# Attention, router and expert tiles on one core: keys between the query weight's low parts, the router fold in three pieces, weights' low parts one group behind

**Trace summary.** How to read it: one execution, slowest core, us unless ns; L and a number is a source line. 1 busy time by engine, 2 the same in 40 slices (tenths; PEclk the granted TensorE clock), 3 DMA queues, 4 the chain that set the end, 5 groups by cost and what they waited for, 6 DMA issues and landing times.

```text
span 1538.2 us, 43726 instructions
## 1 busy us (share of the span) xinstructions
PE 1408.2 (92%) x15435; PEld 925.1 (60%) x15435; DVE 1085.1 (71%) x2235; ACT 954.6 (62%) x1997; POOL 587.5 (38%) x573
## 2 busy tenths in 40 slices
PE   1646799999999999999999999999999999999767
PEld 0425456666666666666666666666666666666433
DVE  7876467777777777777777777777777777776443
ACT  3356866756666666666676666666666666666520
POOL 1123744434444434434434343434443434442320
PEclk9877999999999999999999999999999999999878
DMA  9434588878777788778877777778887877788641
GB/s 361 174 83 94 112 167 183 189 176 201 185 187 174 172 184 192 177 174 191 202 180 185 175 172 187 181 185 183 191 196 182 184 173 175 185 171 176 140 107 42
DMA packets 575513, 267.23 MB, mean 174 GB/s; under 512 B 511819, under 2 KB 552907, under 8 KB 573676
## 3 DMA queue, kind: packets, MB, share of 16 engines
q1 hardware_dynamic: 575468, 266.64, 74.4%
HBM read 91.17 MB, written 33.55 MB: 81 GB/s over the span
## 4 chain that ended last, share of the span: by engine, by line
PE 70%; DVE 10%; ACT 7%; issue 4%; DMA 4%; SPq 3%; POOL 1%; ACTq 0%; DVEq 0%; POOLq 0%
PE lin L520 43%; PE lin L535 16%; ACT wkv_raw L1216 3%; PE scores L624 3%; DMA pt<-wkv_raw 3%; SPq L414 2%; DVE amax L714 2%; PE pv L640 1%; PE pv L642 1%; PE pv L641 1%; DVE score_max L865 1%; DVE z_l L855 1%; PE turn L511 1%; DMA wkv_raw<-on_l 1%; DVE wq_space L746 1%
## 5 line engine op out<-in xcount | busy, mean ns | idle before, releaser
L1375 POOL TENSOR_TENSOR wkv_raw<-wkv_raw 128x512 f16<-128x512 f32 x256 | 296.7, 1159 | 717.3 <-ACT wkv_raw L1202 717.3
L1216 ACT ACTIVATE wkv_raw<-scores,exp_bias,exp_scale 128x128 f32<-128x128 f32 x1024 | 385.7, 457 | 23.9
L520 PE MATMUL lin<-wo_space,wkv_raw 128*128 128x512 f16 x1536 | 374.2, 384 | 15.2 <-DMA wkv_raw<-on_l 15.0
L535 PE MATMUL lin<-xt_h,wq_space 128*128 128x128 f16 x4096 | 381.0, 221 | 1.3 <-DVE wq_space L746 1.3
L535 PE MATMUL lin<-xt_l,wq_space 128*128 128x128 f16 x2048 | 367.1, 221 | 0.0
L535 PEld LDWEIGHTS lin<-xt_h,wq_space 128*128 128x128 f16 x4096 | 318.1, 99 | 8.3 <-issue 1.4
L1211 ACT ACTIVATE exp_bias<-score_max,exp_minus 128x4 f32<-128x4 f32 x256 | 75.6, 295 | 325.9 <-DVE score_max L865 300.4
L865 DVE TENSOR_REDUCE score_max<-scores 128x4 f32<-128x512 f32 x256 | 175.3, 685 | 112.7 <-PE scores L624 112.1
L520 PEld LDWEIGHTS lin<-wo_space,wkv_raw 128*128 128x128 f16 x1536 | 140.0, 98 | 157.5 <-DMA wkv_raw<-on_l 16.1
L535 PEld LDWEIGHTS lin<-xt_l,wq_space 128*128 128x128 f16 x2048 | 202.6, 99 | 0.0
L520 PE MATMUL lin<-a_space 128*128 128x512 f16 x768 | 188.8, 383 | 3.3 <-DMA a_space<-x_l 2.2
(11 more groups left out here) (141 smaller groups left out, 2430.9 us busy)
## 6 DMA issues: line engine op xcount, KB each, us to landing
qt<-q_kept SPq DMA_DIRECT2D x192, 128.0 KB, 3.0
x_in<-x SPq DMA_DIRECT2D x32, 512.0 KB, 3.8
ctx_raw<-ctx_t SPq DMA_DIRECT2D x32, 512.0 KB, 3.7
q_kept<-qf SPq DMA_DIRECT2D x64, 256.0 KB, 2.5
wq_space<-x SPq DMA_DIRECT2D x32, 512.0 KB, 3.8
x_kept<-wo_space SPq DMA_DIRECT2D x32, 512.0 KB, 3.4
out<-x_kept SPq DMA_DIRECT2D x32, 512.0 KB, 2.9
wq_space<-wq SPq DMA_DIRECT2D x4, 1024.0 KB, 14.1
```

The lines of the kernel that those rows point to most:

```text
L520: m = pe.matmul(lin[b][:, :], lhs[:, k, :], rhs[:, block, :], start=(k == 0 and n == 0), stop=(k == last and n == 2))
L535: m = pe.matmul(dst, w[:, KT * h + n, e * P:(e + 1) * P], t[:, n, :], start=False, stop=(n == KT - 1 and p == 2))
L1216: e = act.activation(probs[:, g % 2, head], scores[g % 2][:, head], ACT.Exp, bias=exp_bias[:, g % 2, j:j + 1], scale=exp_scale[:, 0:1])
L1375: pool.tensor_tensor(p_l[par], probs[:, par, :], p_h[par], ALU.subtract).then_inc(p_lo, 1)
```

**Starting point.**

| | before |
|---|---|
| median of 3, us | 1538.48 |
| profiled execution, its own time, us | 1539.96 |
| its span in the profile, us | 1538.2 |
| mean granted TensorE clock | 0.966 of full |
| TensorE busy | 1408.2 us (92%) |
| VectorE busy | 1085.1 us (71%) |
| ScalarE busy | 954.6 us (62%) |
| GpSimd busy | 587.5 us (38%) |

**Task.**

```python
def reference(x, ctx_4096, Wq, bq, Wk, bk, Wv, bv, Wo, bo, A_w, B_w, Wq_w, keys):   # x, ctx: (32, 128, 1024)
    h = layernorm(x)
    Q, K, V = h @ Wq + bq, ctx @ Wk + bk, ctx @ Wv + bv     # 32 query heads, 8 key and value heads, 32 wide
    w = softmax(Q K^T / sqrt(32)); y = w V                  # in each of 32 batches of 128 rows
    x = x + y @ Wo + bo
    h = layernorm(x)
    scores = (h @ Wq_w.T) @ keys.T                          # router: 1024 -> 16 -> 64 experts
    gate = softmax over the top 16 of 64, else 0
    z = (h @ A_w.T) * gate repeated 8 times                 # 64 experts x rank 8 = 512
    return x + z @ B_w.T * 2
```

**Patch.** VectorE's and ScalarE's programs of iteration 0 are written out apart: keys and values come before the query weight's low parts, the scale of the keys between the first and the second eight of them. Of the output weight's eight maxima four stay in iteration 0 and four go to iteration 1. The router fold goes from the end of iteration 0 into iteration 1, in three pieces, and its two raw operands get tiles of their own in place of a share in `pt`. The peak of the output weight is taken before that of the router's. The low parts of the output weight are made one attention group later than the high parts; those of weight A go from GpSimd, which needed a scaled f32 copy by ScalarE, to VectorE, also one group behind, and the scaled copy of A is gone. Weight B stays with GpSimd.

```diff
-        PEAKS = (CTX, WKV, WQ, WR, WO, WA, WB)
+        PEAKS = (CTX, WKV, WQ, WO, WR, WA, WB)
...
-        wr_raw = pt[:, 0, 0:2, :]...
-        keys_sb = pt[0:ROUTER, 1, 0, :].bitcast(F32)
+        wr_raw, keys_sb = sb("wr_raw", [P, KT, ROUTER]), sb("keys_sb", [ROUTER, EXPERTS])
...
 # sync
+                if at(i, 0):
+                    stack_queries(0, 0)
...
-                if a:
+                if a and not at(i, 0):
                     stack_queries(on["a"], 0)
...
 # tensor
+                    if at(i, 1) and h == 0 and k == 0:
+                        pe.wait_ge(fold_kept, 1)
...
-            def fold_router():
+            def fold_turn(h):
...
+            def fold_keys():
...
-            PEAK_AT = {(1, 1): WR, (1, 8): WO, (1, 40): WA, (2, 8): WB}
+            PEAK_AT = {(0, 8): WQ, (1, 2): WO, (1, 20): WR, (1, 40): WA, (2, 8): WB}
...
-                    if step in TURN_AT and not at(i, LAST):
+                    if at(i, 0) and step in (10, 50):
+                        turn_step(i, on, "m" if step == 10 else "k")
+                    elif step in TURN_AT and not at(i, 0) and not at(i, LAST):
...
+                    if at(i, 1) and step in (1, 8):
+                        fold_turn(step // 8)
+                    if at(i, 1) and step == 15:
+                        fold_keys()
...
-                    weight_peak(WQ)
-                if at(i, 0):
-                    fold_router()
...
 # vector
-                for block in range(BLOCKS[WQ]):
-                    weight_low(WQ, block)
...
-                    if job == "split" and n == WO:
+                for job, n, *blocks in split_jobs(i, g - 1) if g else split_jobs(i - 1, KV_HEADS - 1) if at(i, 2) else ():
+                    if job == "split" and n != WB:
                         for block in range(blocks[0], blocks[1] + 1):
                             weight_low(n, block)
...
+            def first_keys(i, on):
+                context_max(i, on)
+                keys_values(i, on)
+                for block in range(KT):
+                    weight_low(WQ, block)
+                key_low(i, on)
+                for block in range(KT, 2 * KT):
+                    weight_low(WQ, block)
+                key_low_part(on)
+                query(i, on["a"], 0)
+                dve.wait_ge(x_loaded, 32)
+                norm_stats(0, 1, x_in)
+                norm_apply(0, 1, x_in, x_in)
+                for j in range(4):
+                    pair_max(WO, j)
...
                 if at(i, 1):
-                    weight_scale(WR)
+                    fold_copy(0)
+                    for j in range(4, 8):
+                        pair_max(WO, j)
                     weight_spread(WO)
...
+                if at(i, 1):
+                    dve.wait_ge(x_loaded, 48)
+                    norm_stats(0, 2, x_in)
+                    norm_apply(0, 2, x_in, x_in)
...
 # scalar
-                            if n != WO:
+                            if n == WB:
                                 act.activation(raw[n][:, block, :], raw[n][:, block, :], ACT.Copy, scale=...).then_inc(
                                     w_scaled[n], 1)
...
+                if at(i, 0):
+                    key_high(i, on)
+                    query_high(i, on["a"], 0)
+                    context_high(i, on)
+                    norm_high(on)
+                    turn_out(i, "k", kt[:, :, :])
+                    return
...
 # gpsimd
-                if at(i, 2):
-                    weight_low(WA, 0, 0)
...
```

More of the change, by code:

```diff
@@ L178, in xattn_ffn_kernel @@
         pt = sb("pt", [P, 2, 2 * GROUP, P], F16)
-        wr_raw = pt[:, 0, 0:2, :].rearrange("p j t -> p (j t)").bitcast(F32).rearrange("p (k r) -> p k r", k=KT)
-        keys_sb = pt[0:ROUTER, 1, 0, :].bitcast(F32)
+        wr_raw, keys_sb = sb("wr_raw", [P, KT, ROUTER]), sb("keys_sb", [ROUTER, EXPERTS])
         inv_sum = sb("inv_sum", [P, 2, GROUP])
@@ L222, in xattn_ffn_kernel @@
         w_top, w_spreaded, w_max_all = (sem(n) for n in ("w_top", "w_spreaded", "w_max_all"))
-        w_scaled = {n: sem(f"w_scaled{n}") for n in (WA, WB)}
+        w_scaled = {WB: sem(f"w_scaled{WB}")}
         bq_max, bq_ready, bq_zero, bq_hi = sem("bq_max"), sem("bq_ready"), sem("bq_zero"), sem("bq_hi")
@@ L643, in times_values @@
                 m.then_inc(pv_ready, 1)
-            def fold_router():
+            def fold_turn(h):
                 pe.wait_ge(w_loaded[WR, 0], 16)
-                pe.wait_ge(keys_loaded, 16)
[L649 to L654, removed]
+                pe.wait_ge(*emptied(0, "Q0"))
+                pe.wait_ge(fold_copied, h)
+                for j in range(4):
+                    t = pe.transpose(lin[2][0:ROUTER, j * P:(j + 1) * P], wr_raw[:, 4 * h + j, :], ident[:, :])
+                t.then_inc(fold_turned, 1)
+            def fold_keys():
+                pe.wait_ge(keys_loaded, 16)
                 pe.wait_ge(fold_copied, 2)
@@ L750, in pair_max, with fold_copy, fold_keep @@
                 weight_max(n, j, raw[n][:, PAIR * j:PAIR * (j + 1), :])
[L752 to L756, removed]
+            def fold_copy(h):
+                dve.wait_ge(fold_turned, h + 1)
+                dve.tensor_copy(wr_turned[:, h * HALF:(h + 1) * HALF], lin[2][0:ROUTER, :]).then_inc(fold_copied, 1)
+            def fold_keep():
                 dve.wait_ge(fold_ready, 1)
@@ L1018, in iteration @@
                 a, b, c, d, n = (s in on for s in "abcdn")
+                if at(i, 0):
+                    first_keys(i, on)
+                    return
                 if at(i, FIRST):
@@ L1029, in iteration @@
                 if at(i, 1):
-                    weight_scale(WR)
+                    fold_copy(0)
+                    for j in range(4, 8):
+                        pair_max(WO, j)
                     weight_spread(WO)
                 scale_job(i, 0)
-                if n:
+                if n and not at(i, 1):
                     norm_apply(0, on["n"], x_in, x_in)
@@ L1039, in iteration @@
                 head_max(on, 1)
+                if at(i, 1):
+                    fold_copy(1)
                 scale_job(i, 1)
+                if at(i, 1):
+                    dve.wait_ge(x_loaded, 48)
+                    norm_stats(0, 2, x_in)
+                    norm_apply(0, 2, x_in, x_in)
                 if a:
@@ L1049, in iteration @@
                 head_max(on, 2)
+                if at(i, 1):
+                    fold_keep()
                 if c:
@@ L1059, in iteration @@
                     key_value_weights()
[L1060 to L1064, removed]
                 weight_job(i, 2)
                 head_max(on, 3)
+                if at(i, 1):
+                    weight_scale(WR)
                 if d:
@@ L1086, in iteration @@
                     key_low_part(on)
+                if at(i, 1):
+                    router_weight()
                 weight_job(i, 4)
@@ L1101, in iteration @@
                 head_out(i, on, 6)
-                if at(i, 0):
-                    for j in range(2, 8):
-                        pair_max(WO, j)
                 weight_job(i, 6)
@@ L1114, in iteration @@
                 weight_job(i, 7)
-                if at(i, 0):
-                    fold_router()
                 if at(i, FIRST):
                     query_weight()
-                    dve.wait_ge(x_loaded, 32)
-                    norm_stats(0, 1, x_in)
             engine_loop(dve, iteration)
@@ L1257, in gate_exponentials, with norm_high @@
                 act.activation(gate_exp[:, :], shifted[:, :], ACT.Exp, scale=undo[:, WR:WR + 1]).then_inc(gate_exp_done, 1)
+            def norm_high(on):
+                act.wait_ge(ln_done[0], on["n"] + 1)
+                act.wait_ge(xt_turned, 32 * on["n"])
+                act.activation(xn_h, x_in[:, :], ACT.Copy).then_inc(xn_hi, 1)
             def iteration(i):
@@ L1280, in iteration @@
                 slot(2)
-                if at(i, 1):
-                    router_weight()
                 weight_job(i, 2)
@@ L1286, in iteration @@
                 if n:
-                    act.wait_ge(ln_done[0], on["n"] + 1)
-                    act.wait_ge(xt_turned, 32 * on["n"])
-                    act.activation(xn_h, x_in[:, :], ACT.Copy).then_inc(xn_hi, 1)
+                    norm_high(on)
                 slot(3)
+                if at(i, 1):
+                    router_weight()
                 if at(i, LAST):
@@ L1383, in iteration @@
                 probs_low(on, 0)
-                if at(i, 2):
-                    weight_low(WA, 0, 0)
+                if at(i, 1):
+                    norm_rstd(0, on["n"])
                 if at(i, 2):
@@ L1392, in iteration @@
                     probs_low(on, g)
-                if at(i, 2):
-                    weight_low(WA, 1, 2)
                 if n:
@@ L1398, in iteration @@
                 probs_low(on, 3)
[L1399 to L1402, removed]
                 probs_low(on, 4)
@@ L1407, in iteration @@
```

(1 more changed line is left out.)

**Predicted.** TensorE bounds the kernel from 208.91 us on, so only an earlier arrival there counts: 9 (start) + 7 (iteration 1) + 8 (iteration 2) = 24 us off 1538.5 gives 1514.5 us, 1502 to 1526 in 8 of 10 cases.

**After the run.**

| | before | after |
|---|---|---|
| median of 5, us | 1538.48 (1536.82 to 1540.95) | 1528.21 (1526.98 to 1531.49) |
| profiled execution, its own time, us | 1539.96 | 1526.98 |
| its span, us | 1538.2 | 1525.1 |
| mean granted TensorE clock | 0.966 | 0.964 |

The account below looks back on a forecast made before the run.

Parts of the forecast that it names:

- 9 us for an earlier start: Start of attention: keys ahead of low parts, half the maxima and the fold later, bring the second group 9 us earlier.
- 7 for iteration 1: Iteration 1, five later groups: 9 us from the low parts' lag, less about 2 us for moved work.
- 8 for iteration 2: Iteration 2: ScalarE's eight scaled copies of A and GpSimd's low parts leave the chain, VectorE has idle time; 8 us.
- Where the end is set: From 208.91 us on TensorE is almost wholly the chain, unchanged; only how much earlier that point comes counts.
- 2 us charged for the moved work: Iteration 1: the fold and the router's scale, now standing in the later groups, cost about 2 us.
- at about 74: Iteration 1, second attention group: put at about 74 us, 9 us earlier, against a second score maximum at 82.95 us.
- 9 us for the lag: Iteration 1: low parts one group behind end VectorE's wait for ScalarE's high part, worth 9 us over five later groups.
- the 4.5 to 5 expected: Iteration 1: a group of 6.8 us keeps about 4.5 to 5 us of work once VectorE's wait goes.
- the strongest way to the other side: Early peaks and fold pieces stall TensorE, ScalarE waits for late low parts; 1545 us; slower given 0.04.

**Why the prediction was right in its direction and wrong in its size.**

The prediction was 1514.5 us, from 9 us for an earlier start, 7 for iteration 1 and 8 for iteration 2. The time was 1528.21 us, outside its range of 1502 to 1526.

**Main cause of the measured gain.** It comes from making the weights' low parts one attention group behind the high parts. With that alone on the old order the kernel took 1531.01 us, ratio 0.995 (0.9934 to 0.9965); with the new order alone 1539.86 us, ratio 1.0003 (0.9991 to 1.0016). Its size is small for two reasons. The lag took VectorE's wait for ScalarE away and put a wait of ScalarE for VectorE in its place, 24.0 us in total; with the low parts moved to the front of each group that wait fell to 0.8 us and the kernel took 1520.67 us. And the new order, which put work of the start between the first groups, lost 7.1 us of its lead there where 2 had been charged; leaving out the fold gave 3.2 us of that stretch back, the rest was not isolated.

**Where the end is set: right.** TensorE is the limit from the second tile's output projection on; that point moved from 208.91 to 200.52 us, 8.4 us, and behind it TensorE is as busy as before (busy for 399.3 and 399.7 of 400 us). By the ratio the whole gain is 8.6 us; the other 2 us of the difference of the medians lie within the scatter of the runs (1526.98 to 1531.49).

**The start, 9 us, and 2 us charged for the moved work: this step failed.** A score maximum is VectorE's first operation of an attention group, eight to an iteration; its starts mark how far a kernel is. The second one did come earlier, but by 6.75 us, at 76.20 us, not at about 74. The prediction took that as won but for 2 us, which it charged to iteration 1 for the fold and the router's scale. With the new order alone the lead over the kernel before fell by 7.1 us from the second maximum to the fifth and ended 2 us behind: the order that was to bring 7 us brought none. The work ahead of the first maximum had been moved, not removed. Four maxima of the output weight (4.5 us), the fold and the statistics of the third tile's input now stand between the first five maxima, and by the fifth the whole change's lead, 15.0 us at the first, was 1.15 us. Without the four maxima (four of eight left out) the step from the first maximum to the second shrank by 2.9 us; without the fold (a constant in its place) the fifth maximum came 3.9 us earlier. Together that is some 7 of the 13.9 us by which the lead shrank from the first to the fifth; the rest was not isolated. TensorE's mean granted clock from 60 to 104 us was 0.80 before and 0.70 after, and no run separates what that did. Row by row the moved work is seen on VectorE between the second and the third maximum:

```profile
77.29 0.68 DVE L763 COPY wq_space<-lin 16x512 f32<-16x512 f32 x1 [0.39 <-PE lin L654]
...
78.77 1.29 DVE L840 BATCH_NORM_STATS2 stats<-x_in 128x6 f32<-128x512 f32 x2
...
81.30 1.63 DVE L851 TENSOR_SCALAR x_in<-x_in,mean_var,rstd 128x1024 f32<-128x1024 f32 x1 [0.68 <-POOL rstd L1389]
82.85 1.21 DVE L815 TENSOR_REDUCE kv_max<-ctx_raw 128x1 f32<-128x1024 f32 x1
```

The third of these rows took 1.63 us, beside a GpSimd instruction (81.23 to 82.38 us); the same operation took 0.81 us at 57.00 us.

**Iteration 1, 7 us: the gain of the lag was right, the net was not.** The 7 us were 9 us for the lag less the 2 us for the moved work. With the lag alone on the old order iteration 1 brought 8.5 us, from 0.1 us behind at its second maximum to 8.35 us ahead at the first of iteration 2. In the whole change the lead grew from 6.75 to only 8.7 us over the same stretch, 1.9 us instead of 7: it fell to 1.15 us by the fifth maximum, as described above, and rose by 7.5 us behind it. Two groups fell from 6.8 to 3.5 us, more than the 4.5 to 5 expected, others gave less.

**Iteration 2, 8 us: this step failed.** It took 54.2 us after the change and 53.8 before. The prediction had removed ScalarE's scaled copies (0.6 us each) and GpSimd's part from the chain and found idle time on VectorE for the new work; what it did not look at is when that work comes in VectorE's program. The low parts stood last in a group, behind waits for other engines, and a high part two blocks on cannot be written before them. The chain of the changed kernel shows it, engine after engine:

```profile
139.95 1.40 DVE wo_space L754 x2
141.34 0.68 DVE a_space L754
142.04 0.72 ACT a_space L1163
142.76 0.96 ACT on_h L1275
...
147.79 0.75 DVE a_space L754
148.56 0.69 ACT a_space L1163
...
155.61 0.76 DVE a_space L754
156.39 1.39 ACT a_space L1163 x2
157.78 0.20 ACT exp_bias L1242
```

VectorE writes a low part, ScalarE's high part follows, and only then ScalarE goes on to work of the attention. In this order VectorE's idle time was no help. The prediction named this ("ScalarE waits for low parts that now come late") as the strongest way to the other side, together with stalls by the fold; it was real, but it ate gains and did not make the kernel slower. It ate the gain of iteration 2 and about 5 us in iteration 1, which took 44.9 us from its second maximum on with the low parts first and 50.1 us without. With the low parts first, iteration 2 took 48.3 us, 5.5 less than before the change, so the 8 us was also some 2.5 too many. The stall of TensorE by the fold was real as well, 5.7 us at step 16, but with the fold in another bank the groups around it gained only 2.1 us, iteration 3 opened 1.2 us earlier and the time (1527.57 us) was the changed kernel's: VectorE had its work to do meanwhile.

**What to carry to other kernels.**

Making a consumer one step later removes its wait only if nobody waits for the consumer in turn: look for the producer's own claim on the space that the consumer frees, and put the late work first in the step, where its input has long been there; here that second move was worth 7.5 us against 10 for the whole change. Work moved out of the way of a start still has to be done before the pipeline is full: follow a lead to the last step that is not bound by the steady limit before counting it. A wait seen on an engine is worth only what the next engine's work leaves of it, here 1 to 2 of 5.7 us.

**What the runs showed of the hardware.**

A low part on VectorE takes 0.74 us (f32 and f16 inputs, both in SBUF), but 1.61 to 2.83 us in the four cases below, in which it runs beside a GpSimd instruction. Timeline of GpSimd in the changed kernel:

```profile
108.94 2.12 POOL L1441 TENSOR_TENSOR ctx_l<-ctx_raw,ctx_h 128x1024 f16<-128x1024 f32 x1 [1.54 <-ACT ctx_raw L1192]
...
123.99 1.16 POOL L1416 TENSOR_TENSOR wkv_raw<-wkv_raw 128x512 f16<-128x512 f32 x1 [3.48 <-ACT wkv_raw L1233]
...
131.29 2.79 POOL L1431 TENSOR_TENSOR wq_space<-wq_space,bo_all 128x1024 f32<-128x1024 f32 x1
```

and the low parts of these moments by their line (times min/median/max in ns, then first and last start in us):

```profile
L754 DVE SCALAR_TENSOR_TENSOR wo_space<-wo_space,apply x1: 2208/2208/2208, 109.4 to 109.4; 128x512 f16<-128x512 f32 x1
...
L754 DVE SCALAR_TENSOR_TENSOR wo_space<-wo_space,apply x1: 1667/1667/1667, 124.0 to 124.0; 128x512 f16<-128x512 f32 x1
...
L754 DVE SCALAR_TENSOR_TENSOR wo_space<-wo_space,apply x2: 1612/2219/2826, 130.3 to 131.8; 128x512 f16<-128x512 f32 x2
```

GpSimd's instructions end at 111.06, 125.15 and 134.08 us, and the low parts beside them at 111.6, 125.7 and 134.6: each about 0.5 us after, whatever their start. The first of the last pair, 1.61 us long, ran beside another GpSimd instruction (130.18 to 131.34 us). The last of all, 2.83 us long, held up the high part that waited for it, and behind that the exponentials at 136.28 us. By the Trainium skill, page "SBUF — State Buffer", section "Who interferes with whom", a VectorE instruction with two SBUF inputs and a GpSimd instruction that reads SBUF exclude each other for the whole length of the one that came first; the trace agrees, with the ends above. The lengths in the trace are thus work and blocking in one, and the busy share of VectorE overstates its work where GpSimd runs beside it.
